# Two dequantisation passes moved from ScalarE to GpSimd in an attention and quantised feed-forward kernel

### What is the reference?

```python
def reference(x, qkvw, qkvb, ow, ob, qweight_gu, qzeros_gu, scales_gu, g_idx_gu, qweight_down, qzeros_down, scales_down, g_idx_down):
    # x: (2, 1024, 512) float32; HIDDEN 512, INTER 1376, GROUP 128
    def attn(x):
        HEADS = 32; hd = 16
        qkv = (x @ qkvw + qkvb).reshape(B, S, 3, HEADS, hd)
        q, k, v = (jnp.transpose(qkv[:, :, i], (0, 2, 1, 3)) for i in range(3))
        probs = jax.nn.softmax(jnp.einsum('bhqd,bhkd->bhqk', q, k) / np.sqrt(hd), axis=-1)
        ctx = jnp.einsum('bhqk,bhkd->bhqd', probs, v)
        return jnp.transpose(ctx, (0, 2, 1, 3)).reshape(B, S, H) @ ow + ob

    def dequant(qw, qz, sc, g_idx):   # 4-bit values, eight to a word
        shifts = jnp.arange(8, dtype=jnp.uint32) * 4
        wq = (qw[:, None, :] >> shifts[None, :, None] & 15).reshape(-1, qw.shape[1]).astype(jnp.float32)
        zq = (qz[:, :, None] >> shifts[None, None, :] & 15).reshape(qz.shape[0], -1).astype(jnp.float32) + 1.0
        return sc[g_idx] * (wq - zq[g_idx])

    def ffn(x):
        w_gu = dequant(qweight_gu, qzeros_gu, scales_gu, g_idx_gu)      # 512 x 2752
        inter = x @ w_gu
        h = silu(inter[..., :INTER]) * inter[..., INTER:]
        return h @ dequant(qweight_down, qzeros_down, scales_down, g_idx_down)   # 1376 x 512

    xn = layernorm(x)
    return x + attn(xn) + ffn(xn)
```

### Which lines change?

Both of ACT's passes of an item go to GpSimd, each as one pass over all columns of the item; ACT keeps the exponentials, the rows of maxima and the copies of the sums. The order on GpSimd is now subtract, value, multiply, high part, low part. DVE's unpacking stays at its steps, as do the loads ahead of an item.

```diff
--- before.py
+++ after.py
@@ -769,11 +769,16 @@
                 pool.wait_ge(z_loaded, 16 * (e + 1))
                 words = qw[0:rows, s, 0:cols].bitcast(I32)
                 nc.gpsimd.tensor_tensor(words, words, zq[0:rows, 0:cols].bitcast(I32), ALU.subtract).then_inc(centred, 1)
+                pool.wait_ge(centred, e + 1)
                 if e + 1 < len(ITEMS):
-                    pool.wait_ge(centred, e + 1)
                     load_zeros(e + 1)
+                to16, neg = SC[item[0] + "_to16"], SC[item[0] + "_to16_neg"]
+                nc.gpsimd.tensor_scalar(wv[0:rows, 0:cols], words, sc[0:rows, to16:to16 + 1], sc[0:rows, neg:neg + 1], ALU.mult, ALU.add)\
+                    .then_inc(shifted_down, 1)
                 pool.wait_ge(shifted_down, e + 1)
                 nc.gpsimd.tensor_tensor(wv[0:rows, 0:cols], wv[0:rows, 0:cols], scw[0:rows, s, 0:cols], ALU.mult).then_inc(weighed, 1)
+                pool.wait_ge(weighed, e + 1)
+                nc.gpsimd.tensor_copy(place(0), wv[0:rows, 0:cols]).then_inc(high_done, 1)
                 pool.wait_ge(high_done, e + 1)
                 nc.gpsimd.tensor_tensor(place(1), wv[0:rows, 0:cols], place(0), ALU.subtract).then_inc(low_done, 1)
 
@@ -789,30 +794,6 @@
                     act.wait_ge(max_placed[u % 2], u // 2 * 16 * HG)
                 act.wait_ge(rows_ready, u + 1)
                 nc.scalar.activation(mrows[:, u % 2], psE[0:HG * MAXROWS, rows_slot(u) % RING], ACT.Copy).then_inc(ring_free, 1)
-
-            def pieces(cols, n, i):
-                return slice(cols * i // n, cols * (i + 1) // n)
-
-            def centred_value(e, item, i, n):
-                rows, cols, _ = shape(item)
-                kind, cut = item[0], pieces(cols, n, i)
-                if i == 0:
-                    act.wait_ge(centred, e + 1)
-                    if not (isinstance(e, int) and e == 0):
-                        act.wait_ge(low_done, e)
-                to16, neg = SC[kind + "_to16"], SC[kind + "_to16_neg"]
-                ins = nc.scalar.activation(wv[0:rows, cut], qw[0:rows, item_buffer(e, item), cut].bitcast(I32), ACT.Identity,
-                                           bias=sc[0:rows, neg:neg + 1], scale=sc[0:rows, to16:to16 + 1])
-                if i == n - 1:
-                    ins.then_inc(shifted_down, 1)
-
-            def high_part(e, item, i, n):
-                rows, cols, place = shape(item)
-                if i == 0:
-                    act.wait_ge(weighed, e + 1)
-                ins = nc.scalar.activation(place(0)[:, pieces(cols, n, i)], wv[0:rows, pieces(cols, n, i)], ACT.Copy)
-                if i == n - 1:
-                    ins.then_inc(high_done, 1)
 
             def copy_sums(u):
                 act.wait_ge(pv_done, (u + 1) * KTS)
@@ -829,11 +810,6 @@
                     copy_rows(u + 1)
                 if k + 1 < STEPS:
                     exps(k + 1, 2, HG)
-                for e, item, (_, value_at, high_at) in items(n, n == ITERS - 1):
-                    if now in value_at:
-                        centred_value(e, item, value_at.index(now), len(value_at))
-                    if now in high_at:
-                        high_part(e, item, high_at.index(now), len(high_at))
                 if s == 0 and u > 0:
                     copy_sums(u - 1)
             copy_sums(UNITS - 1)
```

### What does the profiler show before the change?

One profiled execution on the slowest core, in us unless ns is written; L12 is line 12 of the kernel. 1 busy time (PEld: TensorE's weight loads), 2 busy tenths in 40 slices (PEclk: granted clock), 3 DMA queues, 4 the chain that ended last, 5 costly groups with the idle time before them and its releaser, 6 DMA issues. The chain is left out here.

```text
span 1251.9 us, 17703 instructions
## 1 busy us (share of the span) xinstructions
PE 1161.9 (93%) x6640; PEld 387.0 (31%) x6640; DVE 821.4 (66%) x976; ACT 735.3 (59%) x1384; POOL 246.7 (20%) x195
## 2 busy tenths in 40 slices
PE   5599988989999999999999999989999999999998
PEld 2244421212222222222222222212444444444443
DVE  6565577989999999999999999931431331231231
ACT  2434327988989989888889898984220220220220
POOL 1543232251212312213123122230600000000000
PEclk9799998999999999999999999997999999999999
DMA  7145423251331322403213114012310010010000
GB/s 246 51 121 148 129 70 94 60 137 59 86 94 43 96 60 60 126 29 104 76 60 94 59 45 132 16 43 99 136 68 34 0 67 34 0 67 34 0 0 34
DMA packets 63649, 91.16 MB, mean 73 GB/s; under 512 B 24880, under 2 KB 33360, under 8 KB 63584
## 3 DMA queue, kind: packets, MB, share of 16 engines
q1 hardware_dynamic: 55600, 64.57, 16.7%
q0 software_dynamic: 6176, 25.37, 6.7%
q10 hardware_dynamic: 1808, 0.35, 0.2%
HBM read 64.25 MB, written 25.75 MB: 72 GB/s over the span
## 5 line engine op out<-in xcount | busy, mean ns | idle before, releaser
L118 DVE TENSOR_REDUCE negmax<-psM 128x1 f32<-128x1024 f32 x512 | 603.3, 1218 | 47.5 <-PE psM L109 41.7
L785 ACT ACTIVATE probs<-psE 128x512 f32<-128x512 f32 x1024 | 534.9, 601 | 78.0 <-PE psE L891 77.6
L891 PE MATMUL psE<-qa,ka 50*128 50x512 f16 x1024 | 327.2, 390 | 17.3 <-ACT probs L785 7.3
L109 PE MATMUL psM<-ka,qa 48*128 48x512 f16 x1024 | 296.8, 384 | 14.6 <-DVE negmax L118 12.1
L903 PE MATMUL psV<-probs,va 128*17 128x512 f32 x2048 | 278.5, 612 | 22.3 <-ACT pv_out L820 22.3
L891 PEld LDWEIGHTS psE<-qa,ka 50*128 50x128 f16 x1024 | 80.5, 94 | 358.3 <-ACT probs L785 316.7
L1015 ACT ACTIVATE gated<-psG,sc 128x512 f32<-128x512 f32 (+1 forms) x44 | 30.2, 686 | 211.9 <-PE psU L1087 211.9
L1087 PE MATMUL psG<-xT,wgu 128*128 (+1 forms) x528 | 121.2, 379 | 1.8 <-DVEq L1029 1.8
L1087 PE MATMUL psU<-xT,wgu 128*128 (+1 forms) x528 | 121.2, 379 | 0.0
L1099 PE MATMUL psD<-wd,hT 128*128 128x512 f16 (+1 forms) x528 | 115.3, 379 | 0.0
L1036 DVE SCALAR_TENSOR_TENSOR h<-psU,sc,gated 128x512 f32<-128x512 f32 (+1 forms) x44 | 32.9, 748 | 113.1 <-ACT gated L1015 113.1
(11 more groups left out here) (101 smaller groups left out, 710.1 us busy)
## 6 DMA issues: line engine op xcount, KB each, us to landing
qk_dram<-parts SPq DMA_DIRECT2D x32, 256.0 KB, 2.1
sums_dram<-pv_out SPq DMA_DIRECT2D x32, 256.0 KB, 2.5
qa<-qk_dram SPq DMA_DIRECT2D x96, 64.0 KB, 2.3
ka<-qk_dram SPq DMA_DIRECT2D x96, 64.0 KB, 2.3
qw<-in_L_ffn_qweight_gu POOLq DMA_DIRECT2D x8, 688.0 KB, 5.7
v_dram<-vst SPq DMA_DIRECT2D x16, 272.0 KB, 3.6
va<-v_dram SPq DMA_DIRECT2D x16, 272.0 KB, 3.0
xin<-in_L_attn_x SPq DMA_DIRECT2D x4, 1024.0 KB, 10.0
```

The costliest lines, as they stand in the source:

```text
L109: ins = nc.tensor.matmul(t["psM"][:, r % 2, h * BANK:(h + 1) * BANK], qa[row:row + SPLIT, par, pair, q0:q0 + P], ka[row:row + SPLIT, par, ...
L118: nc.vector.tensor_reduce(t["negmax"][:, (r // PASS) % 2, r % PASS:r % PASS + 1], t["psM"][:, r % 2], axis=AX.X, op=ALU.max, negate=True). ...
L785: nc.scalar.activation(probs[:, k % 3, i], psE[:, exp_slot(k, i) % RING], ACT.Exp, scale=HD ** -0.5).then_inc(ring_free, 1)
L891: nc.tensor.matmul(psE[:, ring_slot(exp_slot(k, i))], ka[row:row + AUG, par, pair, s * P:(s + 1) * P], qa[row:row + AUG, par, pair, half * ...
```

### How fast was the old version?

| | us | share of the span |
|---|---|---|
| median of 3 runs | 1249.16 | |
| the profiled execution | 1253.78 | |
| its span | 1251.9 | |
| PE busy | 1161.9 | 93% |
| DVE busy | 821.4 | 66% |
| ACT busy | 735.3 | 59% |
| POOL busy | 246.7 | 20% |

### Faster or slower?

Run time went up by 1.2%.

The changed kernel takes 1265.18 us (median, 1261.45 to 1270.6) against 1249.31 us (1248.33 to 1253.16): 1.2% slower, a ratio of 1.012 with an interval of 1.0087 to 1.0153. The profiled execution took 1261.45 us, its span is 1259.4 us.

A forecast was written before the change was run, and what follows sets the result against it. DVE's reductions were the floor, its 44.3 us idle time, less about 0.5 us per sums copy, the bound. Recovered waits of 1.0 to 1.3 us over eight iterations gave 8 to 10; 8 off 1249.2 made 1241 us, between 1234 and 1247.5.

The forecast's parts named there:

- the one that put GpSimd off the path: Attention, iteration 2: GpSimd works 17.72 of 82.41 us, so it stays off the path and weights are ready earlier.
- DVE's reductions are the floor: Attention: two row maxima run back to back on DVE in 2.36 us, a step; most dequantisation on ACT fills idle time.
- ACT's relief is worth 1.0 to 1.3 us an iteration: Attention: only DVE idle time caused by ACT's extra pieces comes back; eight iterations give 8 to 10 us.
- My terms as written: Per iteration: high piece ahead of sums copy 0.65 us, two value steps 0.19 each, down item one or two of those.
- GpSimd's passes take 3.1 us each at most: Two more GpSimd passes an item; at the multiply's 3.1 us for 1376 columns, a wide item grows by 6.2 us.
- The strongest other way: GpSimd's longer work delays DVE's unpacking and maxima splitting, 0.15 us on some 120 operations: about 1259 us; slower had chance 0.07.

### Why was the prediction wrong?

I forecast 1241 us, 8 us less than before; the kernel takes 1265 us, about 16 us more. The step that failed is the one that put GpSimd off the path because it has free time (17.7 of 82.4 us busy in four units). The main cause is a meeting of two instructions. On each wide item (1376 columns) GpSimd's product and cast now run at the moment when DVE splits the row maxima. The two operations of DVE, 0.18 us each, then wait for the end of GpSimd's instruction: 1.58 and 1.35 us, 17.6 us more over attention in the trace. With the same passes made to start behind the split the kernel took 1240.4 us. With ACT unchanged and three passes like these added on GpSimd, their results unused, it took 1259.0 to 1270.0 us, 1.1% more than before. An estimate for the changed kernel: 17.6 us for the splits and some 6 for five drops of the clock, less the 8.7 us that ACT's relief gives in eight iterations, is about 15 us; the traces differ by 13.2 us over attention, the medians by 15.9.

Point by point:

- *DVE's reductions are the floor.* Right in the main. With GpSimd's passes started behind the split DVE is busy 77.78 of 81.32 us in four units, PE 76.57 and ACT 69.75. The floor is not two reductions back to back, though: they take 2.36 us, and one of the eight steps of an undisturbed unit 2.53 (20.21 us in all). A stall of 1.40 us on DVE made the unit 1.40 us longer (21.61 against 20.21), while 33 us less of busy time on ACT gave back 9 to 10 us.
- *ACT's relief is worth 1.0 to 1.3 us an iteration, about 8 us in all.* The size was about right: with GpSimd's passes started behind the split 82.41 us fell to 81.32, 1.09 us, and the kernel to 0.9916 of the time before. My terms as written (0.65 us, twice 0.19, and once or twice 0.19) add up to 1.2 to 1.4 us, not to 1.0 to 1.3, and the largest was too large. I gave 0.65 us to ACT's piece of the high part that stood ahead of the copy of the sums, behind which DVE waited 1.15 us. With the piece gone DVE still waited 0.77 us there: it was worth 0.38. The gain shows in the unit that this copy ends, and not in the one in which DVE waited, which kept its 20.29 us. The unit that the copy ends fell from 20.99 us to 20.59 with the value pieces gone (21.99 measured, less the 1.40 of the held-up split) and to 20.21 with the high pieces gone too. The unit with the down item gave 0.31 us.
- *GpSimd's passes take 3.1 us each at most.* The durations were bounded well: value 1.49 us, cast 1.33, product 3.11. A busy sum could not show the danger, which lies in where the passes stand in time.
- *The strongest other way: GpSimd holds up DVE's short operations on SBUF, 0.15 us on some 120 of them, 1259 us, with a chance of 0.07.* That was the mechanism, wrongly sized and far too lightly held. It strikes few operations, each by what is left of a pass: 14 of them in the trace, 13 by 1.2 to 1.4 us and one by 0.7. It could have been read from the trace of before and the code. GpSimd's subtraction ends in step 8 of an iteration's 32; once GpSimd no longer waits for ACT its other four passes follow at once (8.7 us as measured), and the split of the maxima stands in step 10. One second operation of a split with 1086 ns, among a median of 180 ns, was there as well, at 170.3 us under a GpSimd product.
- *The clock was not in the sum.* Behind the stall PE stood 2.86 us, and the granted clock went to 1.2 GHz for some 3.4 us. A unit with both splits held up took 24.0 us: 20.21 undisturbed, 2.57 for the splits, about 1.2 for the clock. With only the value moved, the same unit took 22.0 us with the clock at its full level and 23.2 us where it fell, at the same stall. With the three added passes and ACT unchanged, units with both splits held up took 22.79 us at the full clock and 23.82 us where it fell.

The Trainium skill, page "SBUF — State Buffer", section "Who interferes with whom", says that DVE in a two-port mode, or with two SBUF inputs while GpSimd reads SBUF, takes turns with GpSimd for whole instructions, and that a reduction never contends. The trace agrees: L128, the second operation of the split, with two SBUF inputs, waited until the cast had ended (398.98 against 399.01 us), and the reductions kept their mean of 1219 ns. The page "VectorE: DVE Perf Modes" of the Trainium skill, section "Mode 2×_2P — use both read ports for one tensor", has one-source operations in SBUF use both ports. L126, the first operation of the split, is of that kind, and it waited until the product had ended (397.59 against 397.62 us).

What stays open: the split into stall and clock is read from traced executions. The three others of the changed kernel took 1264.7 to 1270.6 us at mean granted clocks of 0.972 to 0.977, the traced one 1261.45 at 0.980; that they are longer by more drops of the clock is likely, but not shown. What sets on which stall the clock falls was not tried. Why the first iteration took 92.5 us with only the value moved, against 87.3 before, no run shows, nor why one execution with the added passes took 2152 us.

### What carries over to other kernels?

Work moved to a GpSimd with free time was free here only where DVE did not reach its SBUF operations while a pass ran; lay GpSimd's new passes against DVE's short SBUF operations on the timeline, not in busy shares. A short operation in the middle of DVE's critical chain cost what was left of a GpSimd pass, 1.40 us for one of 0.18. Starting the passes behind it (1240.4 us) or cutting them into eight pieces, which also moved the product and the cast behind it (1240.0 us), turned the same offload from a loss of 1.2% into a gain of 0.8%.

### What did the runs show of the hardware?

- A DVE operation held up by GpSimd gets in between two GpSimd instructions that stand back to back: L126 ended at 392.40 us, between a piece that ended at 392.36 and one that ran from 392.35 to 392.83. Under scalings of 172 columns (475 ns each) the splits lost 0.24 us at most, under whole passes up to 1.40 us.
- At the seam of two GpSimd instructions the order is a matter of 0.01 us: L128 starting 0.01 us behind the start of the cast took 1.35 us in one iteration and 0.18 us in another.
- Behind a stall of 1.40 us on DVE, with PE standing 1.7 us, the granted clock fell to 1.2 GHz for some 3.4 us in three of six like iterations, which cost 1.2 to 1.3 us each; behind PE standing 1.95 us it fell in two of three, which cost 1.0 us each.
- Eight small GpSimd instructions are dearer than one: 8 x 475 ns for a scaling that takes 1485 ns whole. The kernel took no more time for it (1240.0 us against 1240.4 with whole passes behind the split), as GpSimd had the time.
